# Label counts of a graph kernel: comparisons on VectorE replaced by sign thresholds on ScalarE

### What does this kernel compute?

```python
h = jnp.maximum(_layernorm(x, axis=-1), 0.0)
for l in range(3):                      # attention over the adjacency mask
    scores = leaky(si[:, :, None] + sj[:, None, :] + attn_b[l])
    attn = softmax(where(mask, scores, -inf)); agg = einsum('bij,bjd->bid', attn, h)
    t = layernorm(h + agg, g1[l], beta1[l])
    h = layernorm(t + gelu(t @ W1[l] + b1[l]) @ W2[l] + b2[l], g2[l], beta2[l])
x = x + h
h = jnp.maximum(_layernorm(x, axis=-1), 0.0)
out = h + einsum('bni,doi->bno', h, weights)
out = out + take(bias, adj, axis=0).sum(axis=2)   # one row of bias for each entry of adj
x = x + out
```

### What does the change do?

For each of 8 thresholds ScalarE computes the sign of (adjacency entry minus threshold), straight from the int32 tile, instead of an equality test on VectorE from a float16 copy. Its eight passes are spread over chunks of the slot in which a group ends and of the one or two slots after it, by how many slots lie between this end and the end of the group before. The bias table is replaced by half the difference of neighbouring rows (the sum, for the first row), so that the sums of signs give the same result. Where three or more slots lie between two ends, the transposed adjacency is loaded one slot earlier.

```diff
+    def apart(self):
+        return min(self.j - SLOT_OF.get((self.group() - 1, L - 1), self.j - 2), 3)
...
-        adjt_h = sb("adjt_h", [P, ROWS], F16)
-        onehot = stage2[:, :, :].bitcast(F16)...
+        over = stage2[:, :, :].bitcast(F16)...
...
+        SIGNS = {3: {(0, 2): range(0, 2), (0, 6): range(2, 4), (0, 7): range(4, 5), (1, 6): range(5, 6), (1, 7): range(6, 7), (2, 1): range(7, 8)},
+                 2: {(1, 1): range(0, 1), (1, 2): range(1, 2), (1, 6): range(2, 4), (1, 7): range(4, 6), (2, 1): range(6, 7), (2, 6): range(7, 8)},
+                 1: {(2, 0): range(0, 2), (2, 1): range(2, 4), (2, 6): range(4, 8)}}
... SyncE
+            def load_turned(n):
+                wait(sp, over_ready, n * LABELS // 2)
+                for s in range(2):
+                    sp.dma_start(adjt_in[s * N:(s + 1) * N, :], adjt_g[n]).then_inc(adjt_loaded, 16)
...
+                if now.ends() and now.apart() == 3:
+                    load_turned(now.group())
                 if v.ends():
                     n = v.group()
                     wait(sp, x_ready, Unit(j - 2).done(R, R))
                     sp.dma_start(x_again[:, :, :], x_g[n]).then_inc(x_again_loaded, 16)
-                    wait(sp, adjt_h_ready, n)
-                    for s in range(2):
-                        sp.dma_start(adjt_in[s * N:(s + 1) * N, :], adjt_g[n]).then_inc(adjt_loaded, 16)
+                if v.ends() and v.apart() < 3:
+                    load_turned(v.group())
... ScalarE, in chunk c, behind Gelu and its copy
+                    for past, unit in enumerate((now, v, a2)):
+                        if not unit.ends() or (past, c) not in SIGNS[unit.apart()]:
+                            continue
+                        g = unit.group()
+                        act.wait_ge(adjt_loaded, g * 32 + 32)
+                        act.wait_ge(wl_ready, 2)
+                        wait(act, counted, g)
+                        for l in SIGNS[unit.apart()][past, c]:
+                            nc.scalar.activation(over[:, l, :], adjt_in[:, :], ACT.Sign, bias=thresholds[:, l:l + 1]).then_inc(over_ready, 1)
... VectorE
+                for first in (0, LO):
+                    rows = slice(first, first + LABELS)
+                    nc.vector.tensor_tensor(lab_step[rows, :], lab_f[rows, :], lab_below[rows, :], ALU.subtract).then_inc(lab_stepped, 1)
+                for n, first in enumerate((0, LO)):
+                    row = slice(first, first + 1)
+                    dve.wait_ge(lab_stepped, 2 + n)
+                    nc.vector.tensor_tensor(lab_step[row, :], lab_f[row, :], lab_below[row, :], ALU.add).then_inc(lab_stepped, 1)
...
-                    if c in (5, 6) and a2.ends():
-                        g = a2.group()
-                        if c == 5:
-                            dve.wait_ge(adjt_loaded, g * 32 + 32)
-                            wait(dve, onehot_ready, g * 2)
-                            nc.vector.tensor_copy(adjt_h[:, :], adjt_in[:, :]).then_inc(adjt_h_ready, 1)
-                            dve.wait_ge(adjt_h_ready, g + 1)
-                            wait(dve, counted, g)
-                        for l in range(LABELS // 4) if c == 5 else range(LABELS // 4, LABELS // 2):
-                            one = nc.vector.tensor_scalar(onehot[:, l, :], adjt_h[:, :], labels[:, l:l + 1], None, ALU.is_equal)
-                        one.then_inc(onehot_ready, 1)
... TensorE
-                        pe.wait_ge(onehot_ready, g * 2 + 2)
+                        pe.wait_ge(over_ready, (g + 1) * LABELS // 2)
...
-                            mm = nc.tensor.matmul(ps_counts[now.there()], pick[:, l, :], onehot[:, l, :],
+                            mm = nc.tensor.matmul(ps_counts[now.there()], pick[:, l, :], over[:, l, :],
```

More of the change, by code:

```diff
@@ L146, in gnn_block @@
         lab_f = sb("lab_f", [LO + LABELS, D])
+        lab_below = sb("lab_below", [LO + LABELS, D])
+        lab_step = sb("lab_step", [LO + LABELS, D])
         g1_r = sb("g1_r", [P, L, D])
@@ L167, in gnn_block @@
         wl_eye = sb("wl_eye", [P, K, D])
-        labels = sb("labels", [P, LABELS // 2])
+        thresholds = sb("thresholds", [P, LABELS // 2])
         pick = sb("pick", [P, LABELS // 2, LO + LABELS], F16)
@@ L212, in gnn_block @@
         rt = sb("rt", [P, 2, R, K, P], F16)
-        adjt_h = sb("adjt_h", [P, ROWS], F16)
         x_again = stage1[1][:, 0, :].rearrange("p (r d) -> p r d", r=R)
-        onehot = stage2[:, :, :].bitcast(F16).rearrange("p l (s d) -> p (l s d)", s=2).rearrange("p (l r) -> p l r", r=ROWS)
+        over = stage2[:, :, :].bitcast(F16).rearrange("p l (s d) -> p (l s d)", s=2).rearrange("p (l r) -> p l r", r=ROWS)
         counts = sb("counts", [LO + LABELS, ROWS], F16)
@@ L238, in gnn_block @@
         lab_in = sem("lab_in")
+        lab_stepped = sem("lab_stepped")
         x_loaded = [sem(f"x_loaded{i}") for i in range(2)]
@@ L317, in gnn_block @@
         rt_in = sem("rt_in")
-        adjt_h_ready = sem("adjt_h_ready")
-        onehot_ready = sem("onehot_ready")
+        over_ready = sem("over_ready")
         counted = sem("counted")
@@ L395, in load_last_map @@
                     sp.dma_start(lab_f[first:first + LABELS, :], lab).then_inc(lab_in, 16)
+                    sp.dma_start(lab_below[first + 1:first + LABELS, :], lab[0:LABELS - 1, :]).then_inc(lab_in, 16)
+                    sp.dma_start(lab_below[first:first + 1, :], lab[LABELS - 1:LABELS, :]).then_inc(lab_in, 16)
+            def load_turned(n):
+                wait(sp, over_ready, n * LABELS // 2)
+                for s in range(2):
+                    sp.dma_start(adjt_in[s * N:(s + 1) * N, :], adjt_g[n]).then_inc(adjt_loaded, 16)
             def body(j):
-                e, w, v, a2, a3 = (Unit(j + i) for i in (3, 1, -1, -2, -3))
+                e, w, now, v, a2, a3 = (Unit(j + i) for i in (3, 1, 0, -1, -2, -3))
                 coming = Unit(MEASURED_IN.get(j, -1))
@@ L574, in prepare_last @@
                 nc.scalar.activation(wl_hi[:, :, :], wl_eye[:, :, :], ACT.Copy, scale=SL).then_inc(wl_hi_ready, 1)
-                act.wait_ge(lab_in, 16 * 2)
+                act.wait_ge(lab_stepped, 4)
                 for first, to in ((0, lab_halves), (LO, lab_hi)):
                     rows = slice(first, first + LABELS)
-                    nc.scalar.activation(to[rows, :], lab_f[rows, :], ACT.Copy, scale=SL).then_inc(wl_hi_ready, 1)
+                    nc.scalar.activation(to[rows, :], lab_step[rows, :], ACT.Copy, scale=SL / 2).then_inc(wl_hi_ready, 1)
             def body(j):
@@ L676, in _ @@
                     label = l + s * (LABELS // 2)
-                    nc.vector.memset(labels[rows, l:l + 1], float(label))
+                    nc.vector.memset(thresholds[rows, l:l + 1], 0.5 - label)
                     for first in (0, LO):
@@ L708, in prepare_last @@
                     nc.vector.tensor_tensor(wl_eye[:, :, :], wl_eye[:, :, :], both[:, :, s, :], ALU.add).then_inc(wl_steps, 1)
+                dve.wait_ge(lab_in, 16 * 6)
+                for first in (0, LO):
[5 more added lines that the diff above has]
+                    nc.vector.tensor_tensor(lab_step[row, :], lab_f[row, :], lab_below[row, :], ALU.add).then_inc(lab_stepped, 1)
+                dve.wait_ge(lab_stepped, 4)
                 dve.wait_ge(wl_hi_ready, 3)
@@ L712, in prepare_last @@
                 low = slice(LO, LO + LABELS)
-                nc.vector.scalar_tensor_tensor(out=lab_halves[low, :], in0=lab_f[low, :], scalar=SL, in1=lab_hi[low, :],
+                nc.vector.scalar_tensor_tensor(out=lab_halves[low, :], in0=lab_step[low, :], scalar=SL / 2, in1=lab_hi[low, :],
                                                op0=ALU.mult, op1=ALU.subtract).then_inc(wl_ready, 1)
```

### What does the profiler show before the change?

One profiled execution on the slowest core, in us unless ns is written; L12 is line 12 of the kernel. 1 busy time (PEld: TensorE's weight loads), 2 busy tenths in 40 slices (PEclk: granted clock), 3 DMA queues, 4 the chain that ended last, 5 costly groups with the idle time before them and its releaser, 6 DMA issues.

```text
span 1409.6 us, 25037 instructions
## 1 busy us (share of the span) xinstructions
PE 1299.6 (92%) x8496; PEld 888.1 (63%) x8496; DVE 1172.4 (83%) x3352; ACT 990.1 (70%) x1613; POOL 883.2 (63%) x1157
## 2 busy tenths in 40 slices
PE   5899999998989999899998989999898999999894
PEld 4566666665656766576675657667565666776562
DVE  5788988889888988888979888898989879788563
ACT  3576877866777677768776776777678677767642
POOL 2455775766576657765775776577567666657742
PEclk9999999999999999999999999999999999999997
DMA  8121211212132223220312222022222112202223
GB/s 269 20 60 31 35 46 30 50 39 68 35 68 65 53 46 71 47 57 16 70 48 46 64 54 57 17 61 75 45 57 45 43 27 38 38 16 53 53 70 80
DMA packets 177487, 76.25 MB, mean 54 GB/s; under 512 B 145968, under 2 KB 173648, under 8 KB 177360
## 3 DMA queue, kind: packets, MB, share of 16 engines
q1 hardware_dynamic: 177360, 74.66, 23.2%
HBM read 32.69 MB, written 8.39 MB: 29 GB/s over the span
## 4 chain that ended last, share of the span: by engine, by line
PE 46%; DVE 22%; ACT 14%; issue 7%; POOL 7%; DMA 2%; SPq 0%; ACTq 0%; DVEq 0%; POOLq 0%
PE ps_f L927 17%; PE ps_h L914 17%; DVE dots_junk L745 4%; DVE act_lo L861 4%; PE ps_a L970 3%; PE ps_a L992 3%; DVE stage L810 3%; ACT ps_h L597 3%; ACT y L634 2%; DVE stats L718 2%; PE ps_a L1007 2%; PE ps_t L953 2%; POOL rstd L485 2%; DVE stats L759 2%; ACT h_hi L621 1%
## 5 line engine op out<-in xcount | busy, mean ns | idle before, releaser
L914 PE MATMUL ps_h<-ht,w_hi 128*128 128x512 f16 x1536 | 459.2, 381 | 40.1 <-DVE act_lo L861 34.9
L597 ACT ACTIVATE ps_h<-ps_h,b_f 128x512 f32<-128x512 f32 x384 | 253.1, 659 | 286.7 <-PE ps_h L914 286.0
L927 PE MATMUL ps_f<-w_hi,act_hi 128*128 128x256 f16 x1536 | 419.5, 273 | 10.4 <-DVE y L767 10.4
L927 PE MATMUL ps_f<-w_hi,act_lo 128*128 128x256 f16 x1536 | 419.1, 273 | 0.0
L927 PE MATMUL ps_f<-w_lo,act_hi 128*128 128x256 f16 x1536 | 419.1, 273 | 0.0
L861 DVE SCALAR_TENSOR_TENSOR act_lo<-ps_h,act_hi 128x512 f16<-128x512 f32 x384 | 262.2, 685 | 88.6 <-ACT act_hi L601 84.7
L914 PE MATMUL ps_h<-ht,w_lo 128*128 128x512 f16 x768 | 292.1, 380 | 0.0
L526 POOL TENSOR_TENSOR hb<-h,g_r 128x256 f32<-128x256 f32 x192 | 156.0, 844 | 196.4 <-ACT h L615 196.4
L485 POOL TENSOR_TENSOR rstd<-var,half 128x4 f32<-128x4 f32 x128 | 172.1, 1344 | 135.4 <-DVE neg_mean L728 135.4
L914 PEld LDWEIGHTS ps_h<-ht,w_hi 128*128 128x128 f16 x1536 | 146.1, 98 | 152.4 <-DVE act_lo L861 46.8
L601 ACT ACTIVATE act_hi<-ps_h 128x512 f16<-128x512 f32 x384 | 229.3, 597 | 12.2
(11 more groups left out here) (99 smaller groups left out, 1950.1 us busy)
## 6 DMA issues: line engine op xcount, KB each, us to landing
x_in<-in_x SPq DMA_DIRECT2D x16, 512.0 KB, 4.2
stage<-in_x SPq DMA_DIRECT2D x16, 512.0 KB, 4.5
out<-stage SPq DMA_DIRECT2D x32, 256.0 KB, 2.2
stage<-in_w SPq DMA_DIRECT2D x6, 1024.0 KB, 9.1
adjt_in<-in_adj_t SPq DMA_DIRECT2D x32, 128.0 KB, 4.2
adj_in<-in_adj SPq DMA_DIRECT2D x16, 128.0 KB, 2.7
attn_r<-in_attn_w SPq DMA_DIRECT2D x1, 768.0 KB, 5.1
ht<-h_hi SPq DMA_TRANSPOSE x48, 3.2
```

The lines of the kernel that those rows point to most:

```text
L597: nc.scalar.activation(held[:, :], held[:, :], ACT.Gelu, bias=b1_f[:, now.p, c:c + 1], scale=1.0 / (SA * SW)).then_inc(act_ready, 1)
L914: mm = nc.tensor.matmul(ps_h[(v.j * C + c) % HELD][:, :], a[:, v.p, k, c * P:(c + 1) * P], ht[v.j % 2][:, b, :, k, :], start=(k == 0 and n ...
L927: mm = nc.tensor.matmul(ps_f[r // 2][:, r % 2, :], a[:, c % RING, r * P:(r + 1) * P], b[:, v.p, c, :], start=(c == 0 and r % 2 == 0 and n ...
```

### How long did it take before?

| what | value |
|---|---|
| time, median of 3 | 1408.85 us (1407.24 to 1411.49) |
| time of the profiled execution | 1411.37 us |
| its span | 1409.6 us |
| TensorE busy | 1299.6 us, 92% |
| VectorE busy | 1172.4 us, 83% |
| ScalarE busy | 990.1 us, 70% |
| GpSimd busy | 883.2 us, 63% |
| chain that ended last, by engine | PE 46%, DVE 22%, ACT 14%, issue 7%, POOL 7%, DMA 2% |

### Did it help?

Change in run time: +0.38%.

| | before | after |
|---|---|---|
| time, median of 13 | 1409.82 us (1407.04 to 1412.35) | 1414.95 us (1413.35 to 1418.93) |
| ratio | | 1.0038 (1.0029 to 1.0048) |
| profiled execution: its own time | 1411.37 us | 1418.93 us |
| its span | 1409.6 us | 1416.8 us |

What follows compares the result with a forecast made beforehand. The prediction took TensorE, 92% busy, to bound the kernel, held up by VectorE where the change acts. It summed 1409 - 28 (waits won back) + 8 (ScalarE's delays) = 1389 us, range 1370 to 1407.

Steps and rivals of the forecast that it cites:

- The 16.5 us at the counting matmuls should go almost entirely: TensorE's counting matmuls wait 13.4 + 3.1 = 16.5 us for VectorE's comparisons over the run; nearly all was to be won back.
- The tail is bound by the layer norm's chain and should hardly move.: At the end of the kernel, the layer norm's chain sets the time; almost no change was expected there.
- The preparation of the bias differences is a few small operations, once.: Making the differences of the bias table, once in the run; no time was put down for it.
- I put 0.5 us for each group on the path: Three signs at chunks 6 and 7 of the ending slot delay ScalarE's next high part; 8 us added in all.
- 72 us taken from VectorE: Copy and comparisons, 4.5 us of VectorE in each of 16 groups, about 72 us removed, less of it on the path.
- I credit a third of the 34.9 us.: TensorE's first product waits 34.9 us for low parts VectorE writes late; about 12 us was to be won back.
- 128 passes of 597 ns, 76 us: ScalarE's added sign passes of 128x512, timed like a copy of that size; ScalarE rises from 70% to some 76%.
- No table for Sign (4%): Sign on ScalarE needs no table load of its own, 1283 ns each; the chance that it does was put at 4%.
- The rival that the prediction named: Products wait for ScalarE: three late passes in 16 groups cost 29 us, only 16.5 won, 1421 us; chance of slower 0.12.

### Why was the prediction wrong?

The prediction said 1389 us; the change took 1414.95 us, and 1409.82 before. The main cause is the place of the last sign. TensorE adds up eight sign tiles at chunk 7 of the second slot after a group's end, and it waits for the last of them. For the groups that end two slots or one slot apart, the change puts the last signs at chunk 6 of that slot, behind ScalarE's exponentials, table loads and layer norm. One sign moved from chunk 6 to chunk 1, in the four groups two slots apart, took the kernel to 1402.2 us. The last four signs moved from chunk 6 to chunk 2, in the three groups at the end, gave 1408.1 us. The opposite move, chunk 1 to chunk 6 in the nine groups three slots or more apart, which were in good order, made it 1462.7 us.

Point by point:

- *"The 16.5 us at the counting matmuls should go almost entirely, since the signs are mostly made one or two slots earlier."* This step, the main term of the sum, failed. The wait rose to 27.3 us (18.3 in four places, 9.0 in one). "Mostly earlier" was true of the signs, but a wait for eight goes by the last. Where groups end three slots apart the last sign stands at chunk 1 and the wait, 8.7 us, did go.
- *No term for the clock.* Behind the waits for the last sign, 4.2 to 4.7 us each, TensorE's granted clock in the four counting slots was down to 0.90 to 0.95, where before it was 1.00: the counting matmuls, for example, took up to 3.61 us instead of 1.91. With the sign at chunk 1 these slots were 27.2 us shorter, while the waits had been 18.3 us, so a slot lost about one and a half times what it waited. The Trainium skill ("TensorE: Matmul & The Clock Gate", Part 1) says that the array goes to half rate, 1.2 GHz, when it has been idle; this trace agrees, with 128x512 matmuls of 379 ns as the median and 634 ns as the longest. The kernel before waited 3.4 us at one place in the same slots and kept 1.00, so not every wait of this size has that cost.
- *"The tail is bound by the layer norm's chain and should hardly move."* It lost 5.5 us, because the late signs hold back the next adjacency load, and the second read of the input stands behind that load in SyncE's order. Moving these signs to chunk 2 won 6.9 us.
- *"The preparation of the bias differences is a few small operations, once."* Their size was missed: with them left out the kernel took 1412.2 us, 2.7 us less, and their slot went from 31.6 back to 28.3 us.
- *"I put 0.5 us for each group on the path"* for the three signs at chunks 6 and 7 of the ending slot. The cost was looked for at the wrong signs: where groups end three slots apart, TensorE's wait for low parts fell from 14.1 to 5.3 us, although those signs are there. ScalarE did add 4.5 us of other waits to eight groups in that stretch, 0.56 us each, for the turned attention weights (`pt`) and normalized rows (`h`), so the size came out near by luck.
- *72 us taken from VectorE.* The 4.5 us of one group were taken for all 16; the copies and comparisons of the whole run were 68.5 us, and VectorE's busy time fell by 62.4 us.
- *"I credit a third of the 34.9 us."* This was too low: the wait for low parts fell by 18.4 us, more than half. Taking the comparisons from VectorE won 16.3 us from slot 18 to 43 alone.
- *128 passes of 597 ns, 76 us.* They took 714 ns and 87.2 us, in ScalarE's groups of after (line, operation, shapes, count, busy us, mean ns, idle before):

```profile
L626 ACT ACTIVATE stage<-adjt_in,thresholds 128x512 f16<-128x512 int32 x128 | 87.2, 714 | 3.6 <-DMA adjt_in<-in_adj_t 2.9 <-PE ps_h L1029 0.7
L613 ACT ACT_TABLE_LOAD x47 | 60.3, 1283 | 9.6 <-PE ps_h L936 8.8
```

  The row of the copy was the wrong one to take. The Trainium skill ("ScalarE: Activation LUTs", What ACT_TABLE_LOAD costs) gives about 280 ns + 0.833 ns an element for a pass whose bias is one value a partition. For 512 elements that is an estimate of 707 ns, and the trace agrees with 714. It mattered little: ScalarE's busy time rose by 77.6 us, to 75% of the span, and what hurt was the place of single signs.
- *No table for Sign (4%).* The forecast that there would be none held: as many table loads before Gelu as there were, 47.

The rival that the prediction named, ScalarE becoming what the products wait for, with 1421 us, was nearest to what came. It put the cost at the wrong signs and on all 16 groups, while the loss was made by the last signs of seven.

With the two places mended and the label differences left out the kernel took 1388.8 us, 20.8 us below before. So a gain of about the forecast size is in the change, and three costs hid it: the last sign of four groups, the last signs of three, and the preparation of the differences. Some 2.7 us of it are not to be had in this way, since the result needs the differences. That 1388.8 us stands so near the forecast of 1389 is luck: the waits that VectorE gave back were larger than credited, and other costs than the 8 us put down took from them. One of these was a wait behind the first: with the last sign early, ScalarE waited 14.6 us for adjacency loads that are issued late, and 12.5 of the 27.2 us won in the counting slots came back in the slots behind them. Loading the adjacency ahead of the second read of the input brought the kernel to 1395.1 us, from 1402.2 with the sign alone, and took back 4.3 of the 12.5 us in those slots. That the rest there comes from GpSimd's chain is read from waits only and was not tested. All mended places together with a complete label table were not measured either.

### What carries over to other kernels?

When work moves to another engine, ask of every consumer which of its inputs comes last in the new engine's program order, and what stands ahead of it there; how much of it comes early counts for nothing. Look at each stretch of an irregular schedule by itself: here a gain of 16 us in the regular stretch was more than eaten by a handful of places elsewhere. And once a late step is mended, the step ahead of it, here a load that nobody had waited for, can turn into the next wait.

### What did the runs show of the hardware?

Waits of 3.2 to 4.7 us for a late sign cost TensorE about one and a half times their length, the wait and then slower matmuls: four waits of 18.3 us in all lengthened their slots by 27.2 us, and eight of 27.7 us lengthened their stretch by 41.3 us. Eight counting matmuls took 2.8 to 3.6 us behind such waits, and 1.91 us where the granted clock was 1.00. This is no rule for every wait: with the last sign moved to chunk 1, a wait of 3.5 us for ScalarE's normalized rows stood in a slot whose granted clock was 1.00, and one of 3.8 us in a slot at 0.90. A pass of 128x512 with a bias for each partition, from int32 to float16, took 714 ns on ScalarE, against 598 ns for a copy with a constant scale.
